# Batch norm inside a fused four-layer graph network: the order of the statistics, the sign of a mean, and a relu in two halves

## The diff under test

The half statistics of the first halves, which stood in pairs ahead of and behind the last bank's statistics, now stand elsewhere: that of row tile 0 alone behind `add_column(2)`, and that of tiles 1 to 3 each between one row tile's moments and the next one's last addition. The mean isn't multiplied by -1; instead the shift is computed as beta minus the product. The last bank's relu is issued as two instructions of 256 columns, each with its own semaphore increment, and the third and fourth of the last transposes wait for the second of them.

```diff
@@ ScalarE @@
                 act.wait_ge(S["bn_coef"], t + 1)
-                nc.scalar.activation(bn_t[:, t, :], bank[4 + t][:, :], ACT.Relu, bias=shift[:, t:t + 1],
-                                     scale=rstd[:, t:t + 1]).then_inc(S["bn_ready"], 1)
+                for n in range(1 if t < NT - 1 else 2):
+                    cut = slice(0, N) if t < NT - 1 else slice(n * N // 2, (n + 1) * N // 2)
+                    nc.scalar.activation(bn_t[:, t, cut], bank[4 + t][:, cut], ACT.Relu, bias=shift[:, t:t + 1],
+                                         scale=rstd[:, t:t + 1]).then_inc(S["bn_ready"], 1)
@@ VectorE, bn_coefs @@
                 link(nc.vector.scalar_tensor_tensor(out=bn_mean[:, c], in0=mv[:, t, 0:1], scalar=colp("b_l", t),
                                                     in1=colp("b_l", t), op0=ALU.add, op1=ALU.subtract))
-                link(nc.vector.tensor_single_scalar(bn_mean[:, c], bn_mean[:, c], -1.0, ALU.mult))
                 dve.wait_ge(S["bn_std"], t + 1)
...
                 nc.vector.scalar_tensor_tensor(out=shift[:, c], in0=rstd[:, c], scalar=bn_mean[:, c],
-                                               in1=colp("beta1", t), op0=ALU.mult, op1=ALU.add
+                                               in1=colp("beta1", t), op0=ALU.mult, op1=ALU.subtract, reverse1=True
                                                ).then_inc(S["bn_coef"], 1)
@@ VectorE, the order @@
             link(add_column(1))
-            for t in (0, 1):
-                mark(half_stats(t, 0))
             bn_coefs(3)
             add_column(2).then_inc(S["third_added"], 1)
-            for t in (2, 3):
-                mark(half_stats(t, 0))
+            mark(half_stats(0, 0))
             dve.wait_ge(S["third_added"], 1)
             link(add_last(0))
             for t in range(NT):
                 ln_moments(t)
                 if t < NT - 1:
+                    mark(half_stats(t + 1, 0))
                     mark(add_last(t + 1))
                 ln_coef(4, t, divided=True)
@@ TensorE, back @@
                 for c in range(NT):
+                    if t == NT - 1 and c == NT // 2:
+                        pe.wait_ge(S["bn_ready"], NT + 1)
```

## The program it belongs to

```python
# layer 1: mean over neighbours, two matrices, batch norm over the nodes
h = mean_agg @ W_l.T + b_l + x @ W_r.T
mu = jnp.mean(h, axis=0)
var = jnp.var(h, axis=0)
h = (h - mu) * jax.lax.rsqrt(var + EPS) * gamma + beta
return jax.nn.relu(h) + x
# around it, and into layer 2 (two graph convolutions)
h = jnp.maximum(_layernorm(x, axis=-1), 0.0)
x = x + _L1_gnn_ref(h, edge_index, ...)
h = jnp.maximum(_layernorm(x, axis=-1), 0.0)
x = x + _L2_gnn_ref(h, edge_index, ...)
```

## The kernel as it stood

| what | us |
|---|---|
| time, median of 3 runs | 392.02 |
| time of the profiled execution | 392.54 |
| its span in the profile | 391.0 |
| TensorE (PE) busy | 370.5 |
| VectorE (DVE) busy | 310.8 |
| ScalarE (ACT) busy | 173.6 |
| first transpose of the last bank starts (L1582) | 281.80 |
| relu of row tile 0 for the next product ends (L510, 284.18 + 0.81) | 284.99 |
| first matmul of the next product starts (L1226) | 285.14 |

### Profiler output for the unedited kernel

How to read it: one execution, slowest core, us unless ns; L and a number is a source line. 1 busy time by engine, 2 the same in 40 slices (tenths; PEclk the granted TensorE clock), 3 DMA queues, 4 the chain that set the end, 5 groups by cost and what they waited for, 6 DMA issues and landing times.

```text
span 391.0 us, 5095 instructions
## 1 busy us (share of the span) xinstructions
PE 370.5 (95%) x1778; PEld 279.4 (71%) x1778; DVE 310.8 (79%) x657; ACT 173.6 (44%) x291; POOL 4.2 (1%) x19
## 2 busy tenths in 40 slices
PE   2879999999999999999989999999999999999994
PEld 1545566666666888887768788887678878787873
DVE  5889999999939689897886978499875778578246
ACT  4754665463136233443467723361363531125530
POOL 4000000000000000000000000000000000000000
PEclk9999999999999999999999999999999999999999
DMA  7602445343226000066400320400320023000002
GB/s 236 256 1 70 133 158 160 106 135 113 72 63 234 1 3 0 2 216 244 185 2 1 109 108 17 197 2 0 120 97 0 3 95 120 1 2 0 2 0 107
DMA packets 16360, 32.92 MB, mean 84 GB/s; under 512 B 1360, under 2 KB 1488, under 8 KB 16336
## 3 DMA queue, kind: packets, MB, share of 16 engines
q1 hardware_dynamic: 15744, 32.25, 23.8%
q10 hardware_dynamic: 592, 0.36, 0.4%
HBM read 21.07 MB, written 1.05 MB: 57 GB/s over the span
## 4 chain that ended last, share of the span: by engine, by line
PE 75%; DVE 16%; ACT 5%; issue 3%; DMA 2%; ACTq 0%; DVEq 0%
PE acc L1394 12%; PE bank L1376 10%; PE bank L1479 7%; PE bank L1268 6%; PE bank L1270 6%; PE bank L1249 4%; PE bank L1464 3%; PE acc L1249 3%; PE acc L1268 3%; PE acc L1270 3%; PE acc L1450 3%; DVE big_rounded L655 2%; PE acc L1226 2%; PE bank L1226 2%; PE acc L1544 2%
## 5 line engine op out<-in xcount | busy, mean ns | idle before, releaser
L1394 PE MATMUL acc<-wide_rounded,c_rounded 128*126 128x512 f32 x200 | 59.5, 438 | 0.7 <-ACT acc L462 0.7
L1394 PEld LDWEIGHTS acc<-wide_rounded,c_rounded 128*126 128x126 f32 x200 | 36.9, 187 | 19.7 <-issue 13.0
L795 DVE TENSOR_SCALAR wide_rounded<-iota_f,picked 128x512 fp32r<-128x512 f32 x100 | 42.2, 480 | 1.5 <-issue 1.1
L481 ACT COPY z_sb<-acc 126x512 f32<-126x512 f32 x37 | 21.6, 585 | 41.9 <-PE acc L1394 33.1
L505 ACT ACTIVATE wide<-wide,low_col 128x512 f32<-128x512 f32 x32 | 21.3, 715 | 32.9 <-DVE low_col L908 32.8
L628 DVE TENSOR_TENSOR wslot_rounded<-wslot,wide_rounded 128x512 fp32r<-128x512 f32 x24 | 16.2, 687 | 22.5 <-ACT wslot L375 22.5
L1479 PEld LDWEIGHTS bank<-v_sb,big 128*128 128x128 f32 x256 | 29.7, 192 | 4.7 <-issue 4.3
L1479 PE MATMUL bank<-v_sb,big 128*128 128x65 f32 x256 | 31.6, 277 | 0.0
L801 DVE TENSOR_TENSOR c_rounded<-row_bc,wslot_rounded 128x1008 fp32r<-128x1008 bf16 x25 | 30.0, 1200 | 0.0
L1376 PE MATMUL bank<-t_sb,wslot 128*128 128x512 f32 x64 | 29.5, 594 | 0.5 <-ACT t_sb L457 0.5
L655 DVE TENSOR_TENSOR big_rounded<-big,big_rounded 128x1024 fp32r<-128x1024 f32 x24 | 29.1, 1221 | 0.4
(11 more groups left out here) (306 smaller groups left out, 763.4 us busy)
## 6 DMA issues: line engine op xcount, KB each, us to landing
big<-z_sb SPq DMA_DIRECT2D x36, 252.0 KB
big<-in_w SPq DMA_DIRECT2D x4, 2048.0 KB, 7.8
x_sb<-in_x SPq DMA_DIRECT2D x8, 256.0 KB, 5.1
big<-in_w_3t SPq DMA_DIRECT2D x2, 1024.0 KB, 6.7
row_bc<-in_rows SPq DMA_DIRECT2D x7, 256.0 KB, 6.4
wslot<-in_wq SPq DMA_DIRECT2D x1, 1024.0 KB, 9.4
wslot<-in_wk SPq DMA_DIRECT2D x1, 1024.0 KB, 11.3
wslot<-in_wv SPq DMA_DIRECT2D x1, 1024.0 KB, 13.3
```

The source lines that it names most:

```text
L481: nc.scalar.copy(stage[0:BROWS, b % STAGES, :], a).then_inc(S["staged"], 1)
L795: nc.vector.tensor_scalar(hot_ring[:, u, k, :], iota_f[:, :], picked[:, 0, s0 + k:s0 + k + 1], None, ALU.is_equal)
L1394: last = nc.tensor.matmul(to, st_ring[:, u, 2 * k + a, :, :].rearrange("p w k -> p (w k)"), hot_ring[:, u, k, :], start=False, stop=False, ...
```

## Forecast, written ahead of the run

The prediction took the last bank's chain through the twelve filler matmuls as the bound: relu 0.65 us sooner (0.43, 0.11 and 0.11), fillers 0.7 us sooner, handed on to the end, giving 391.3 us, range 390.95 to 391.75.

## Timing with the edit

The edit hardly moved the run time (-0.17%).

| what | us |
|---|---|
| before, median of 19 runs | 391.97 (391.69 to 392.46) |
| after, median of 19 runs | 391.34 (390.98 to 391.65) |
| after over before, 95% interval | 0.9983 (0.9976 to 0.999) |
| profiled execution, span before and after | 391.0 and 390.0 |

The account below looks back on a forecast made before the run.

Parts of the forecast that it names:

- The last bank's statistics ahead of two half statistics: VectorE, last bank: without two half statistics (0.76 us) ahead, its statistics start with the full bank, 0.43 us sooner.
- The negation: VectorE, bank coefficients: dropping it gains 0.11 us on the last bank and 0.11 us through the first.
- The relu in halves: ScalarE, last bank: halves of about 0.5 us each, the second ending a little later than the whole (0.78 us).
- the fillers' path: Last bank's statistics, relu, transposes, then twelve filler matmuls on TensorE: fillers start near 281.6 instead of 282.30, 0.7 us gained.
- The fillers bind: TensorE, ahead of the next product: the twelve filler matmuls set its start, so the gain is 0.7 us.
- Row tile 0's branch: VectorE, addition and layer norm: addition 0.95 us sooner, reciprocal 0.75 us sooner; tile ready just ahead of the fillers' end.
- No loss on row tiles 1 to 3: Next product: tiles ready within TensorE's pace; otherwise each is delayed 0.38 us, near 392.4 us (slower: chance 0.05).

## Afterwards

### Why the prediction was right, and where its steps weren't

The forecast was 391.3 us, and 391.34 us was measured. The number came out right, but the path that the forecast took for the one that binds was the wrong one. The main cause of the measured 0.63 us is that row tile 0 gets through batch norm, addition and layer norm 0.67 us sooner (stretch from the first batch norm statistics to the next product 16.16 us before, 15.49 us after), and that the next product waits for just that. 0.45 us of it is the last bank's statistics, which now wait for the bank alone and no longer for two half statistics and a pause of VectorE; 0.21 us is the addition of row tile 0 starting 1.06 us behind the relu instead of 1.27, from the relu in halves. What is left is the shorter chain of the last bank's coefficients (0.03 us) less the moved half statistic (0.02 us).

- The last bank's statistics ahead of two half statistics: forecast 0.43 us sooner for that, and 0.11 more for an earlier bank. Measured 0.45 together; with the half statistics moved alone it was 0.40. Right in its mechanism, but a bank isn't taken up the moment it is full: the statistics start 0.11 us behind the end of its last matmul. With the bank 0.12 us sooner in the stretch (9.53 to 9.41 us), that leaves 0.33 us for the order. The step also overlooked that VectorE lost the same time a second way: a pause of 0.35 us ahead of the third bank's reciprocal pushed everything in its queue back, though both inputs of the reciprocal were there. With the negation alone left out, and the half statistics where they were, the last statistics came 0.42 us sooner. With the negation left out of the first two banks only, the third bank's negation and reciprocal ran without the pause and the kernel took 391.75 us against 392.25, so it is the number of instructions ahead that counts and not the negation in that bank. Each of the two parts alone takes away nearly the whole 0.4 us, since behind either one the bank itself is what is waited for. That is why the order, the sign and the halves alone take 0.36, 0.47 and 0.16 us off the stretch (0.99 together), and all at once 0.67.
- The negation: forecast 0.11 us on each of the first and last banks. Measured from the last statistics to the last relu: 2.02 us before, 1.99 after. The square root on ScalarE is the later input as soon as the negation is gone, with a wait of 0.18 us, where 0.08 was counted (0.19 less 0.11). The term was mis-sized by 0.08 us. By its own time the negation is worth nearly nothing; most of the 0.47 us that leaving it out brings by itself is the pause of 0.35 us, which no longer shows.
- The relu in halves: forecast of a first half 0.5 us long, with the second ending a little later than the whole. Measured: first transpose 0.62 us behind the relu's start instead of 0.83, the fillers no sooner for it. With the relu whole again in the changed kernel the product started 0.22 us later in the stretch, and the kernel took 391.72 us. The prediction reckoned with the halves only on the fillers' path, where they brought nothing, and not for the addition of row tile 0, where they brought 0.21 us.
- "The fillers bind", that is the twelve matmuls whose result nobody reads hold the next product back, is the step that failed. With 10 fillers instead of 12 in the kernel before, TensorE idled 0.52 us until row tile 0's relu was there, and the kernel took 392.09 us against 392.08. In the changed kernel the fillers start 0.46 us sooner than before (12.86 instead of 13.32 us from the first statistics), not 0.7, and the product 0.67 us sooner. But the changed kernel comes close: from the rows of 12 and of 10 fillers (2.75 and 2.32 us) twelve hold TensorE for an estimated 2.58 us, and the product starts 2.63 us behind the first of them. By that estimate a further gain on row tile 0 would be worth only 0.05 us without fewer fillers.
- Row tile 0's branch: forecast 0.95 us sooner to its addition, 0.2 us given back to the moved half statistic, 0.75 in all. Measured 0.69 sooner (0.48 with the relu's start, 0.21 behind it), of which 0.02 is given back. VectorE was ready for the addition sooner, but it waits for its transpose (0.15 us idle). And the half statistic, 0.37 us in its row, takes 0.29 us from its start to the next one's, in a gap where VectorE waited for the square root anyway. The two mistakes (the gain 0.26 us too large, the loss behind it 0.18 us too large) nearly cancelled, and this branch, taken by the prediction for the one that is just in time, was the one that counted. The fillers' path was given 0.7 us and got 0.46, and the forecast holds only because the other branch came to nearly the same sum. So the number was right partly by luck.
- No loss on row tiles 1 to 3, which the way to a slower kernel needed: their relus start at 284.70, 286.32 and 287.95 us, all ahead of TensorE's need, and its 32 matmuls run without idle time.

The Trainium skill ("Runtime: NRT & Kernel Launch", Instruction fetch mechanics) says that an engine's instructions come by DMA in blocks, the next fetched while the current one runs, and that crossing a block's end is "mostly hidden". If the pause ahead of the third bank's reciprocal is such a crossing, hidden isn't what the trace of before shows: it is 0.35 us of idle VectorE on the path. What the traces show for it is in the section on the hardware below; that it is a block's end isn't proved by any run here.

### What to carry to other kernels

Where two things end within a few tenths of a microsecond of each other, the chain of waits names only one of them: before counting on a filler or any other queued work as the bound, look for the start of the next stage being a constant distance behind one candidate (here 0.95 or 0.96 us behind the start of row tile 0's relu in all eight kernels that were traced, but 2.63 to 2.87 us behind the first filler). When parts of a change serve the same wait, their gains do not add. And look in the waits for an idle time whose inputs were already there: such a pause can be worth more than the instruction next to it.

### What the runs showed of the hardware

VectorE paused for 0.34 to 0.35 us ahead of one and the same instruction, the third bank's reciprocal, in all four kernels that keep every negation (the kernel before, and it with only the half statistics moved, with 10 fillers, and with only the relu in halves), and in none of the four that have two or three negations fewer ahead of it. With two fewer, the same negation and reciprocal follow each other without it. In each of the eight traces one transfer of 0.01 MB on an instruction queue falls between 277.0 and 277.8 us. Before, it is the only one from 270 to 280 us, 0.6 to 0.8 us behind the end of the pause:

```profile
q14 instruction: 1, 0.01, 14.2%
```

That row is from the DMA view of before for 277.6 to 277.8 us (queue, kind, packets, MB, share of 16 engines). With the negations alone left out the instruction that stands at the same place of the stream is the addition of the second column; it starts at 276.58 us, and the transfer lies between 277.0 and 277.2 us. After it is 276.70 us and 277.2 to 277.4 us; with the half statistics alone moved 276.33 us (the reciprocal, behind its pause) and 277.0 to 277.2 us. So the transfer follows the place in the stream at 0.4 to 0.9 us in all of them, which fits a reload of instructions there but doesn't show it: it also comes 8.7 to 8.8 us behind the first statistics in all eight traces, whether or not instructions were left out, so it could as well belong to another engine. That the queue carries VectorE's instructions is likely, but not shown, from a later transfer on it, which comes at 333.8 to 334.6 us in the four kernels with every negation and at 341.5 to 344.6 us in the four others. In the three kernels with all negations left out a 0.68 us addition stands at the place of the pause, with two left out the short shift just ahead of it; the pause can be hidden behind the addition, but whether it is, no run shows.

The granted clock of TensorE was 1.00, its level of 2.4 GHz, through the stretch, before and after.
